# Two transformer layers on one core: q and k in two float32r parts on row halves of TensorE instead of three bfloat16 parts

## The chip, the cores and the metric

One core of a Trainium2 chip runs the whole kernel in one launch. The metric is device time in microseconds (us) from start to end of an execution; lower is better. Engine names: PE is TensorE, PEld its weight loads, DVE is VectorE, ACT is ScalarE, POOL is GpSimd, SP is SyncE, which issues the transfers.

## The reference

Input x has 4 sequences of 1024 tokens with 256 channels, in float32. Two layers follow each other, and each adds an attention and a feed-forward to x, both computed from the normalised x:

```
xn = layernorm(x)
x  = x + attention0(xn) + moe(xn)          # layer 0
xn = layernorm(x)
x  = x + attention1(xn) + linear(ln(xn))   # layer 1
```

Both attentions have 16 heads of 16 channels. Layer 0 adds biases, rotates q and k by position, and takes the softmax of q k / 4 over the keys up to the query. Layer 1 has no rotation; it multiplies q k by a 0/1 causal mask and takes the softmax over all 1024 keys, so a later key counts with score 0. The feed-forward of layer 0 routes each token to 2 of 32 slots of rank 16; that of layer 1 is one product with the signs of a weight matrix. The result must agree in float32, which is why q and k are handed to the score matmul in several short parts whose products are summed.

## The kernel before

The work is cut into 8 stages (STAGES, line 42), one sequence in one layer each, two sequences alternating. In a stage the tokens are normalised and transposed (lines 1130 to 1137), and q and k are projected in 8 units of 512 tokens by 128 channels (project, line 1139). In layer 0 a unit is then rotated, by ACT and POOL (lines 650 to 660 and 740 to 748) or at the start by DVE (line 935).

Each projected unit is split into three bfloat16 parts whose sum is the float32 value. ACT rounds the first part (line 782), POOL subtracts it (665), ACT rounds the second (787), POOL subtracts it into the third (672). The unit itself lies in one of two buffers (unit_slot, line 416). SP then copies the parts to QS and KS (send_stack, line 556): twice a stage, 12 transfers, in which every part comes to lie at the rows that Q_PARTS and K_PARTS (lines 25 and 26) give it. So 6 products of parts are summed in one matmul over 6 x 16 = 96 rows, head after head along the columns.

The scores are computed twice, for 4 groups of 4 heads in a stage. The first time (max_unit, line 1203) a matmul of 96 rows gives queries by keys, and DVE takes the row maxima (line 1049). A causal block gets -3e38 from a second matmul, identity by mask, over 128 rows (line 1214). split_maxima (line 1051) splits the negated maxima into three bfloat16 parts; PE transposes them, ACT copies them out, and one transfer puts them on three further rows of QS, beside which KS holds ones (ACT writes these at the start, line 712). The second time (scores, line 1222) a matmul of 99 rows gives keys by queries with the maximum already subtracted, again with a mask matmul on causal blocks (line 1239), and ACT takes the exponential into PT (line 816). A unit of MAXU or EXPU (line 66) fills at most one bank of 512 columns: up to four heads where a block is narrow. There are 38 of either in a group.

weighted_values (line 1242) multiplies PT by the values in float32, four heads at a time on four 32-column strips of the array. The outputs are transposed, scaled, transposed again and projected; the feed-forward matmuls, float32 too, are spread between (helper line 1111).

Every engine works through its own list of steps in order. A planner (plan, line 97, and run_plan) writes these lists out ahead: it knows a cost, a due time and the predecessors of each step, and puts the earliest next. Maxima are due about a group ahead of the exponentials. PSUM is held by four banks for everything in W_KINDS (used in turn), three for scores and one for the weighted values.

Of the kernel before, what the change touches and what calls it, by code (L numbers as in the profile page):

```python
# [5 lines left out]
F32 = mybir.dt.float32  # L6
BF16 = mybir.dt.bfloat16
# [4 lines left out]
P = 128  # L12
# [12 lines left out]
Q_PARTS = (0, 0, 1, 0, 2, 1)  # L25
K_PARTS = (0, 1, 0, 2, 0, 1)
KR = len(Q_PARTS) * DH
KM = KR + 3
# [6 lines left out]

STACK = sorted(((i, kind) for i in range(len(Q_PARTS)) for kind in range(2)), key=lambda s: (Q_PARTS, K_PARTS)[s[1]][s[0]])
STACK_TERM = [(Q_PARTS, K_PARTS)[kind][i] for i, kind in STACK]
# [8 lines left out]
def max_units():  # L46
    out = []
    for qb in range(NT):
        for seg in range(1 if qb < 4 else 2):
            w = BANK if seg == 0 and qb >= 4 else (qb % 4 + 1) * P  # L50
            n = min(BANK // w, GH)
            out += [(seg, qb, j, n, w, seg == 1 or qb < 4) for j in range(0, GH, n)]
    return out


def exp_units():
    out = []
    for half in range(2):
        for kb in range(4 * half + 4):
            w = BANK - max(kb - 4 * half, 0) * P  # L60
            n = min(BANK // w, GH)
            out += [(half, kb, j, n, w) for j in range(0, GH, n)]
# [34 lines left out]
def plan():  # L97
# [9 lines left out]
    mm = lambda cols, passes: cols * passes / 2.4 + 4 * passes  # L107
    dv = lambda cols: cols / 0.96 + 130
# [8 lines left out]
    job("dve", ("init", 0), 2400, 60e3, [("sp", ("weights", 1)), ("pool", ("third", 1, NW - 1))])  # L117
    job("pool", ("wmax",), 13000, 60e3, [("dve", ("init", 0))])
    for h in range(HEADS):
        job("act", ("ones", h), 1050, 50e3 + 3e3 * h, [("act", ("second", 0, 3))] + [("act", ("ones", h - 1))] * (h > 0))  # L120
# [4 lines left out]
    for k, (b, l) in enumerate(STAGES):  # L125
# [34 lines left out]
        for c in range(NW):  # L160
# [4 lines left out]
            slot = [("pool", ("third", k, c - 2))] if c > (1 if k else 5) else [("pool", ("third", k - 1, NW - 2 + c))] if k else []  # L165
            done = (emptier(("qk", k, c)), ("qk", k, c))
            if (k, c) in ROTATED:
                i = ROTATED.index((k, c))
                used = [("pool", ("rope",) + ROTATED[i - 1])] if i else [("dve", ("qk", 0, NW // 2 - 1))]
                job("act", ("swap", k, c, 0), 690, due, [("pe", ("qk", k, c))] + used)  # L170
                job("act", ("swap", k, c, 1), 690, due, [("pe", ("qk", k, c))] + used)
                job("act", ("qk", k, c), 690, due, [("act", ("swap", k, c, i)) for i in range(2)] + slot)
                job("pool", ("rope", k, c), 3850, due, [done])
                done = ("pool", ("rope", k, c))
            else:
                job(done[0], done[1], 3100 if l == 0 else ac(512), due, [("pe", ("qk", k, c))] + slot)
            job("act", ("first", k, c), 640, due, [done] + land)
# [1160 lines left out]
```

## Time and profile before

| | us |
|---|---|
| three timed runs | 1518.55, 1519.88, 1522.26 |
| median of them | 1519.88 |
| span of the profiled execution | 1518.4 |
| PE busy | 1450.5 |
| DVE busy | 1066.4 |
| ACT busy | 916.9 |
| POOL busy | 336.6 |

The span runs from the first to the last instruction of one profiled execution; its own time is known by this span only, and the median of the timed runs lies 1.5 us over it. Busy times of engines overlap. A PE record includes a fixed part in which the next matmul already runs, so a mean duration is more than what a matmul holds the engine for; the distance from one start to the next says that. The mean granted clock of PE was 0.984 of full speed.

### The profile page before, as it was taken

How to read it: one execution, taken by the hardware profiler on the slowest of the kernel's cores; microseconds unless marked ns; L12 is line 12 of the kernel's file. 1: busy time of each engine (PE TensorE's matmuls, PEld its weight loads, DVE VectorE, ACT ScalarE, POOL GpSimd, SP SyncE). 2: the span in 40 equal slices, each digit the busy share in tenths (PEclk: the TensorE clock that was granted, in tenths of full speed). 3: DMA queues.
4: the chain of work that ended last, by engine and by line, in shares of the span. 5: the costliest groups of instructions: out<-in, count | busy, mean ns of one | idle time of the engine just before them, and what ended most of it. 6: DMA issues, size and time to landing. Idle time of an engine off the chain costs nothing.

```text
span 1518.4 us, 27171 instructions
## 1 busy us (share of the span) xinstructions
PE 1450.5 (96%) x10398; PEld 814.2 (54%) x10398; DVE 1066.4 (70%) x2434; ACT 916.9 (60%) x1761; POOL 336.6 (22%) x303
## 2 busy tenths in 40 slices
PE   6799999999999999998999989999999999999997
PEld 4365455655457554654555645556554655457444
DVE  6957865778686778578667687477777678785851
ACT  3546656466665756566565565754757576664674
POOL 5333333030202202125140053500302130201000
PEclk9699999999999999999999999999999999999999
DMA  7221030300303030410300502103030300303000
GB/s 216 56 53 33 2 84 2 73 14 2 85 4 82 2 85 2 99 43 1 85 2 5 137 1 53 33 2 84 2 85 2 84 2 2 85 14 100 2 2 28
DMA packets 44096, 66.29 MB, mean 44 GB/s; under 512 B 7328, under 2 KB 18880, under 8 KB 43968
## 3 DMA queue, kind: packets, MB, share of 16 engines
q1 hardware_dynamic: 43968, 64.56, 17.8%
q8 instruction: 83, 1.36, 0.4%
q14 instruction: 45, 0.37, 0.1%
HBM read 9.23 MB, written 4.19 MB: 9 GB/s over the span
## 4 chain that ended last, share of the span: by engine, by line
PE 83%; DVE 9%; ACT 5%; issue 2%; POOL 1%; DMA 0%; ACTq 0%; DVEq 0%
PE WB L1111 25%; PE O L1258 16%; PE WB L1211 16%; PE ST L1236 14%; PE ST L1239 4%; PE WB L1214 3%; ACT PT L816 3%; DVE mxa L1049 2%; PE WB L1266 2%; DVE suffix L983 1%; PE WB L1136 1%; PE WB L1177 1%; DVE mxb L1049 1%; PE WB L1274 1%; DVE attn L1083 1%
## 5 line engine op out<-in xcount | busy, mean ns | idle before, releaser
L816 ACT ACTIVATE PT<-ST 128x512 f32<-128x512 f32 (+1 forms) x1216 | 625.0, 581 | 269.1 <-PE ST L1239 218.7
L1049 DVE TENSOR_REDUCE mxa<-WB 128x1 f32<-128x512 f32 (+3 forms) x864 | 528.4, 663 | 155.3 <-PE WB L1214 99.8
L1236 PE MATMUL ST<-QS,KS 99*128 99x512 bf16 (+3 forms) x1536 | 432.8, 329 | 18.8 <-ACT PT L816 14.2
L1211 PE MATMUL WB<-KS,QS 96*128 96x512 bf16 (+3 forms) x1536 | 432.1, 332 | 8.7 <-ACT proj L732 3.7
L1258 PE MATMUL O<-PT,Vaug 128*17 128x512 f32 (+3 forms) x3072 | 285.0, 489 | 4.7 <-ACT PT L816 4.0
L1049 DVE TENSOR_REDUCE mxb<-WB 128x1 f32<-128x384 f32 (+3 forms) x352 | 212.9, 635 | 48.1 <-PE WB L1214 47.6
L1236 PEld LDWEIGHTS ST<-QS,KS 99*128 99x128 bf16 x1536 | 146.7, 98 | 171.8 <-ACT PT L816 65.5
L1211 PEld LDWEIGHTS WB<-KS,QS 96*128 96x128 bf16 x1536 | 146.8, 98 | 145.7 <-DVE mxa L1049 31.5
L1214 PE MATMUL WB<-negmask,identb 128*128 128x128 bf16 x1024 | 198.9, 221 | 0.0
L1239 PE MATMUL ST<-negmaskT,identb 128*128 128x128 bf16 x1024 | 198.0, 220 | 0.0
L1258 PEld LDWEIGHTS O<-PT,Vaug 128*17 128x17 f32 x3072 | 70.4, 96 | 155.7 <-issue 102.4
L1214 PEld LDWEIGHTS WB<-negmask,identb 128*128 128x128 bf16 x1024 | 101.1, 99 | 32.3 <-issue 7.3
L665 POOL TENSOR_TENSOR proj<-proj,parts 128x512 f32<-128x512 f32 x60 | 69.2, 1157 | 216.8 <-ACT parts L782 216.8
L1239 PEld LDWEIGHTS ST<-negmaskT,identb 128*128 128x128 bf16 x1024 | 100.6, 98 | 28.3 <-issue 1.5
L647 POOL TENSOR_TENSOR x<-x,brow 128x512 f32<-128x512 f32 x32 | 42.1, 1314 | 311.5 <-DVE xn L932 311.5
L672 POOL TENSOR_TENSOR parts<-proj,parts 128x512 bf16<-128x512 f32 x60 | 69.5, 1162 | 49.3 <-ACT parts L787 49.3
L694 POOL TENSOR_TENSOR ev<-later_v,e_all 128x544 f32<-128x544 f32 x16 | 17.8, 1111 | 267.5 <-DVE attn L1083 219.8
L1111 PE MATMUL WB<-xT,w_k 128*128 128x512 f32 x128 | 65.5, 636 | 9.3 <-DVE Vaug L1041 8.8
L1111 PE MATMUL WB<-xT,w_q 128*128 128x512 f32 x128 | 62.1, 608 | 2.3 <-DVE mxa L1049 1.2
L1111 PE MATMUL WB<-w_u,xT 128*128 128x512 f32 x128 | 61.7, 607 | 0.0
L1111 PE MATMUL WB<-w_v,ghT 128*128 128x256 f32 x256 | 61.7, 384 | 0.0
L1111 PE MATMUL WB<-w_o,xn 128*128 128x256 f32 x256 | 60.6, 385 | 0.1
(148 smaller groups left out, 1440.0 us busy)
## 6 DMA issues: line engine op xcount, KB each, us to landing
QS<-parts SPq DMA_DIRECT2D x96, 256.0 KB, 4.5
KS<-parts SPq DMA_DIRECT2D x96, 256.0 KB, 4.6
x<-in_x SPq DMA_DIRECT2D x4, 1024.0 KB, 5.6
out<-x SPq DMA_DIRECT2D x8, 512.0 KB, 3.0
QS<-nmT SPq DMA_DIRECT2D x32, 24.0 KB
w_q<-in_w_q SPq DMA_DIRECT2D x2, 256.0 KB, 6.0
w_k<-in_w_k SPq DMA_DIRECT2D x2, 256.0 KB, 6.0
cos<-in_cos SPq DMA_DIRECT2D x1, 512.0 KB, 5.4
```

Source lines behind the costliest of these rows:

```text
L647: pool.tensor_tensor(xs, xs, row, ALU.add).then_inc(biased.sem, 1)
L665: pool.tensor_tensor(unit_slot(k, c), unit_slot(k, c), parts[:, 0, kind, hf * BANK:(hf + 1) * BANK], ALU.subtract).then_inc(rest1.sem, 1)
L672: pool.tensor_tensor(parts[:, 2, kind, tok], unit_slot(k, c), parts[:, 1, kind, tok], ALU.subtract).then_inc(part3.sem, 1)
L816: act.activation(PT[:, q % PT_SLOTS, j:j + n, 0:wd], src, ACT.Exp, scale=float(SCALE[STAGES[k][1]])).then_inc(exp_done.sem, 1)
L1049: dve.tensor_reduce(dst, bank, AX.X, ALU.max).then_inc(emptied, 1)
L1111: mm = pe.matmul(dst, lhsT, rhs, start=(i == 0), stop=(i == len(pairs) - 1))
L1211: mm = pe.matmul(bank[:, q * wd:(q + 1) * wd], QS[0:KR, h + qb * P:h + (qb + 1) * P], KS[0:KR, h + seg * BANK:h + seg * BANK + wd], start= ...
L1214: mm = pe.matmul(bank[:, (q + 1) * wd - P:(q + 1) * wd], identb[:, :], negmask[:, :], start=False, stop=True)
L1236: mm = pe.matmul(ST[:, o + i * wd:o + (i + 1) * wd], KS[0:KM, h + kb * P:h + (kb + 1) * P], QS[0:KM, h + q0:h + q0 + wd], start=True, stop ...
L1239: mm = pe.matmul(ST[:, o + i * wd:o + i * wd + P], identb[:, :], negmaskT[:, :], start=False, stop=True)
L1258: mm = pe.matmul(O[32 * j:32 * j + VA, BANK - cols:BANK], Vaug[:, kb, h * VA:(h + 1) * VA], PT[:, slot, j, 0:cols], start=(kb == 0), stop= ...
L1266: mm = pe.transpose(bank[:, n * P:(n + 1) * P], OT[:, t, n * P:(n + 1) * P], ident[:, :])
```

## The change

q and k are split into two parts instead of three, in the type float32r (four bytes an element, of which the kernel counts on 12 bits), and 3 products instead of 6 are summed: 3 x 16 = 48 rows, with two rows for the maxima 50. Even heads take rows 0 to 49 and odd heads rows 64 to 113 of QS and KS, two heads of a pair above each other in the same columns. A unit holds heads of one side only, at most two, and units alternate between the sides; there are 40 of either kind in a group. The causal mask of a unit is two matmuls over the 64 rows of its side, one for the lower 64 rows of the block and one for the upper, over all heads of the unit at once. The first part is written in place of the swapped half of the unit and the second in place of the unit, both in the tile that the transfers read (parts, 2 x 2 x 1024 float32), so the two unit buffers go. An evacuation of a projection therefore waits for the transfers of the stack before (parts_sent). The maxima are split in two, transposed in float32 and sent in two transfers, one for each side. The ones beside the keys come from two transfers instead of 16 activations. The planner's costs and predecessors follow.

```diff
-Q_PARTS = (0, 0, 1, 0, 2, 1)
-K_PARTS = (0, 1, 0, 2, 0, 1)
+Q_PARTS = (0, 0, 1)
+K_PARTS = (0, 1, 0)
 KR = len(Q_PARTS) * DH
-KM = KR + 3
+KM = KR + 2
+SIDE = P // 2
...
# max_units and exp_units
-            n = min(BANK // w, GH)
+            n = min(BANK // w, GH // 2)
...
+    sides = lambda n, cols, cut: n * max(110, cols / 4.8) + cut * (n * 40 + 30)
...
-                job("pe", ("max", k, g, i), mm(n * wd, 1) + 60 * n * diag, due, [("sp", ("stack", k, g // 2, NSTACK - 1))]
+                job("pe", ("max", k, g, i), sides(n, wd, diag), due, [("sp", ("stack", k, g // 2, NSTACK - 1))]
...
-        QS = sb("QS", [P, HEADS * T], BF16)
-        KS = sb("KS", [P, HEADS * T], BF16)
-        parts = sb("parts", [P, 3, 2, T], BF16)
+        QS = sb("QS", [P, PAIRS * T], F32R)
+        KS = sb("KS", [P, PAIRS * T], F32R)
+        parts = sb("parts", [P, 2, 2, T])
...
# send_stack
-                sp.dma_start(stack[row:KR:len(Q_PARTS), ot * HC * T:(ot + 1) * HC * T],
-                             parts[:, term, kind, :]).then_inc(turn.sem, 16)
+                sp.dma_start(stack[row:row + DH, ot * HC // 2 * T:(ot + 1) * HC // 2 * T].bitcast(F32),
+                             parts[side:P:2, term, kind, :]).then_inc(turn.sem, 16)
...
# POOL: the second part
-                pool.tensor_tensor(parts[:, 2, kind, tok], unit_slot(k, c), parts[:, 1, kind, tok],
-                                   ALU.subtract).then_inc(part3.sem, 1)
+                pool.tensor_tensor(part(1, k, c).bitcast(F32R), part(1, k, c), part(0, k, c), ALU.subtract).then_inc(part2.sem, 1)
...
# ACT: before a projection is evacuated
+            def parts_sent(k, c):
+                for turn in lane:
+                    if c >= NW // 2:
+                        act.wait_ge(*turn.upto(k, NSTACK // LANES))
+                    elif k:
+                        act.wait_ge(*turn.upto(k, 0))
...
# max_unit
-                for q in range(n):
-                    h = (g * GH + j + q) * T
-                    mm = pe.matmul(bank[:, q * wd:(q + 1) * wd], QS[0:KR, h + qb * P:h + (qb + 1) * P],
-                                   KS[0:KR, h + seg * BANK:h + seg * BANK + wd], start=True, stop=not diag)
-                    if diag:
-                        mm = pe.matmul(bank[:, (q + 1) * wd - P:(q + 1) * wd], identb[:, :], negmask[:, :], start=False, stop=True)
+                side = j % 2 * SIDE
+                for q in range(n):
+                    h = (g * GH // 2 + j // 2 + q) * T
+                    mm = pe.matmul(bank[:, q * wd:(q + 1) * wd], QS[side:side + KR, h + qb * P:h + (qb + 1) * P],
+                                   KS[side:side + KR, h + seg * BANK:h + seg * BANK + wd],
+                                   start=q == 0, stop=q == n - 1 and not diag)
+                if diag:
+                    cells = bank[:, 0:n * wd].rearrange("p (h k) -> p h k", h=n)
+                    rows = slice(side, side + SIDE)
+                    wide = lambda t: t.unsqueeze(1).broadcast_to([SIDE, n, t.shape[-1]])
+                    pe.matmul(cells[:, :, wd - P:wd], low_rows(side), wide(negmask[rows, side:side + P]), start=False, stop=False)
+                    mm = pe.matmul(cells[:, :, wd - SIDE:wd], high_rows(side), wide(negmask[rows, side:side + SIDE]),
+                                   start=False, stop=True)
...
# scores: the same with KM rows, the mask over 64 columns a head first and 128 second
```

## Rows read from the trace of the kernel before

**Rows 1.** The page's head: span, then busy us, share of the span, instructions.
```profile
span 1518.4 us, 27171 instructions
PE 1450.5 (96%) x10398; PEld 814.2 (54%) x10398; DVE 1066.4 (70%) x2434; ACT 916.9 (60%) x1761; POOL 336.6 (22%) x303
```
**Rows 2.** The page's chain that ended last, by engine and by line.
```profile
PE 83%; DVE 9%; ACT 5%; issue 2%; POOL 1%; DMA 0%; ACTq 0%; DVEq 0%
PE WB L1111 25%; PE O L1258 16%; PE WB L1211 16%; PE ST L1236 14%; PE ST L1239 4%; PE WB L1214 3%; ACT PT L816 3%; DVE mxa L1049 2%; PE WB L1266 2%; DVE suffix L983 1%; PE WB L1136 1%; PE WB L1177 1%; DVE mxb L1049 1%; PE WB L1274 1%; DVE attn L1083 1%
```
**Rows 3.** PE's groups by shape: count | busy us, mean ns | idle before.
```profile
L1211 PE MATMUL WB<-KS,QS 96*128 96x512 bf16 x768 | 271.6, 387 | 3.8 <-ACT proj L732 2.6 <-DVE mxa L1049 0.6
L1236 PE MATMUL ST<-QS,KS 99*128 99x512 bf16 x768 | 266.4, 384 | 13.9 <-ACT PT L816 10.8
L1214 PE MATMUL WB<-negmask,identb 128*128 128x128 bf16 x1024 | 198.9, 221 | 0.0
...
L1211 PE MATMUL WB<-KS,QS 96*128 96x384 bf16 x256 | 77.9, 331 | 2.8 <-DVE mxa L1049 1.6 <-ACT proj L732 1.1
L1111 PE MATMUL WB<-xT,w_k 128*128 128x512 f32 x128 | 65.5, 636 | 9.3 <-DVE Vaug L1041 8.8 <-DVE attn L1083 0.5
...
L1211 PE MATMUL WB<-KS,QS 96*128 96x256 bf16 x256 | 54.9, 275 | 1.9 <-DVE attn L1083 1.9
...
L1211 PE MATMUL WB<-KS,QS 96*128 96x128 bf16 x256 | 37.2, 222 | 0.1
```
**Rows 4.** PE's timeline in a stretch of scores: start us, us, then the group.
```profile
509.21 0.38 PE L1211 MATMUL WB<-KS,QS 96*128 96x512 bf16 x1
509.43 0.22 PE L1214 MATMUL WB<-negmask,identb 128*128 128x128 bf16 x1
509.49 0.38 PE L1211 MATMUL WB<-KS,QS 96*128 96x512 bf16 x1
```
**Rows 5.** Timelines of PE and its weight loads around line 1258, three places.
```profile
210.28 1.70 PE L1258 MATMUL O<-PT,Vaug 128*17 128x512 f32 x16
211.91 0.70 PE L1111 MATMUL WB<-xT,w_k 128*128 128x512 f32 x1
...
258.84 0.55 PE L1177 MATMUL WB<-ident,gh 128*128 128x128 f32 x3
...
506.56 0.59 PE L1111 MATMUL WB<-xT,w_k 128*128 128x512 f32 x1
507.08 1.91 PE L1258 MATMUL O<-PT,Vaug 128*17 128x512 f32 x16
...
507.08 0.13 PEld L1258 LDWEIGHTS O<-PT,Vaug 128*17 128x17 f32 x8 [0.76 <-ACT PT L816]
```
**Rows 6.** Timeline of the weight loads of the router.
```profile
23.36 3.54 PEld L1111 LDWEIGHTS WB<-w_r,xT 128*128 128x128 f32 x31 [0.24 <-issue]
```
**Rows 7.** PE's timeline: first stretch of scores, a change to a projection, last stretch.
```profile
53.05 0.22 PE L1211 MATMUL WB<-KS,QS 96*128 96x128 bf16 x1
...
505.16 0.22 PE L1239 MATMUL ST<-negmaskT,identb 128*128 128x128 bf16 x1
505.22 0.65 PE L1111 MATMUL WB<-xT,w_k 128*128 128x512 f32 x1
...
1502.54 0.23 PE L1236 MATMUL ST<-QS,KS 99*128 99x128 bf16 x1
```
**Rows 8.** Groups by shape of DVE, ACT and POOL that the change touches.
```profile
L1049 DVE TENSOR_REDUCE mxa<-WB 128x1 f32<-128x512 f32 x640 | 404.8, 682 | 81.0 <-PE WB L1211 54.6 <-PE WB L1214 25.9
L1049 DVE TENSOR_REDUCE mxa<-WB 128x1 f32<-128x384 f32 x128 | 65.0, 551 | 31.2 <-PE WB L1214 30.9
L1064 DVE CAST nmp<-mrest 128x32 bf16<-128x32 f32 x32 | 8.4, 261 | 1.1
L1065 DVE TENSOR_TENSOR nmp<-mrest,nmp 128x32 bf16<-128x32 f32 x32 | 6.2, 192 | 1.1
...
L816 ACT ACTIVATE PT<-ST 128x512 f32<-128x512 f32 x960 | 522.3, 603 | 232.7 <-PE ST L1239 183.5 <-PE ST L1236 45.6
L816 ACT ACTIVATE PT<-ST 128x384 f32<-128x384 f32 x256 | 112.0, 495 | 36.5 <-PE ST L1239 35.2
L787 ACT ACTIVATE parts<-proj 128x512 bf16<-128x512 f32 x60 | 37.9, 632 | 11.9 <-POOL proj L665 11.4
L782 ACT ACTIVATE parts<-proj 128x512 bf16<-128x512 f32 x60 | 37.3, 629 | 26.0 <-POOL proj L660 23.4 <-DMA QS<-parts 2.2
L712 ACT ACTIVATE KS<-cos 3x1024 bf16<-3x1024 f32 x16 | 16.0, 1044 | 0.2
...
L672 POOL TENSOR_TENSOR parts<-proj,parts 128x512 bf16<-128x512 f32 x60 | 69.5, 1162 | 49.3 <-ACT parts L787 49.3
```
**Rows 9.** The page's transfers: count, KB each, median us to landing.
```profile
KS<-parts SPq DMA_DIRECT2D x96, 256.0 KB, 4.6
```

More of the change, by code:

```diff
@@ L6 @@
 F32 = mybir.dt.float32
+F32R = mybir.dt.float32r
 BF16 = mybir.dt.bfloat16
@@ L50, in max_units @@
             w = BANK if seg == 0 and qb >= 4 else (qb % 4 + 1) * P
-            n = min(BANK // w, GH)
-            out += [(seg, qb, j, n, w, seg == 1 or qb < 4) for j in range(0, GH, n)]
+            n = min(BANK // w, GH // 2)
+            out += [(seg, qb, j, n, w, seg == 1 or qb < 4) for j in range(GH) if j < 2 or n == 1]
     return out
@@ L60, in exp_units @@
             w = BANK - max(kb - 4 * half, 0) * P
-            n = min(BANK // w, GH)
-            out += [(half, kb, j, n, w) for j in range(0, GH, n)]
+            n = min(BANK // w, GH // 2)
+            out += [(half, kb, j, n, w) for j in range(GH) if j < 2 or n == 1]
     return out
@@ L116, in plan @@
     job("dve", ("gate",), 600, 25e3, [("act", ("wz",))])
-    job("dve", ("init", 0), 2400, 60e3, [("sp", ("weights", 1)), ("pool", ("third", 1, NW - 1))])
+    job("dve", ("init", 0), 2400, 60e3, [("sp", ("weights", 1)), ("pool", ("rest", 1, NW - 1))])
     job("pool", ("wmax",), 13000, 60e3, [("dve", ("init", 0))])
-    for h in range(HEADS):
-        job("act", ("ones", h), 1050, 50e3 + 3e3 * h, [("act", ("second", 0, 3))] + [("act", ("ones", h - 1))] * (h > 0))
+    job("sp", ("keys",), 200, 40e3, [("sp", ("weights", 1))], 4000.0)
     job("dve", ("init", 1), 1200, 62e3, [("pool", ("wmax",))])
@@ L186, in plan @@
                 if n == STACK_TERM.index(term):
-                    need = need + [(("act", "act", "pool")[term], (("first", "second", "third")[term], k, 4 * ot + 3))]
+                    need = need + [(("act", "pool")[term], (("first", "rest")[term], k, 4 * ot + 3))]
                 job("sp", ("stack", k, ot, n), 1100, at(0.2) if ot == 0 else at(0.7), need, 3500.0)
@@ L414, in build, with part @@
         xT = sb("xT", [P, KC, T])
-        def unit_slot(k, c):
-            return PT[:, 0, c, :] if k == 0 and c < NW // 2 else proj[:, c % 2, :]
-        rope_b = sb("rope_b", [P, BANK])
-        proj = sb("proj", [P, 2, BANK])
+        def part(term, k, c):
+            kind, ot, hf = chunk(c)
+            return parts[:, term, kind, hf * BANK:(hf + 1) * BANK]
         gh = sb("gh", [P, 2, FF])
@@ L604, in load_weights @@
                     load_weight("rest", n)
[L606 removed]
+            run = {"load": load_x, "weights": load_weights, "keys": ones_below_keys, "stack": send_stack, "send": send_maxima, "store": store}
             for s in ORDER["sp"]:
@@ L747, in halves_exchanged @@
                 half = slice(at, at + P // 2)
-                act.activation(rope_b[to:to + P // 2, :], bank_of(("qk", k, c))[half, :], ACT.Identity, bias=bcol[half, kind, ot:ot + 1])
+                act.activation(part(0, k, c)[to:to + P // 2, :], bank_of(("qk", k, c))[half, :], ACT.Identity, bias=bcol[half, kind, ot:ot + 1])
             def values(k, i):
@@ L834, in attention_turned @@
                                ACT.Copy).then_inc(bank_empty["act"], 1)
-            run = {"wz": gate_exp, "ones": ones_below_keys, "sqrt": square_root, "xT": tokens_turned, "first": first_part, "second": second_part,
+            run = {"wz": gate_exp, "sqrt": square_root, "xT": tokens_turned, "first": first_part,
                    "moe": gates, "gT": hidden_turned, "e": later_scale, "exp": exponentials,
```

202 lines of the change are left out of this document (96 added, 106 removed).

## The prediction

> **What bounds the kernel now.** I read four views, in this order. The page's totals say that TensorE (PE) is busy for 96% of the span, VectorE (DVE) for 70% and ScalarE (ACT) for 60% [rows 1]. The chain of waits says the same of the path: 83% of it is PE, 9% DVE, 5% ACT, and lines 1211, 1214, 1236 and 1239, which the change rewrites, hold 37% [rows 2]. The groups by shape give what a column costs: from 128 to 512 columns a bf16 score matmul grows from 222 to 387 ns, 0.43 ns a column over a fixed 0.167 us that neighbours overlap [rows 3]. The timeline confirms it: 0.22 us after a 512-column matmul the next one starts, and 0.06 us after a mask [rows 4]. So a shorter matmul here shortens the kernel, as long as PE stays the longest engine.
>
> **Score matmuls.** There are 768 of 512 columns and 256 each of 384, 256 and 128 in either kind [rows 3]: 589,824 columns, 252 us, for both kinds 504 us. The change streams the same columns, but each matmul uses 64 of the 128 rows, and neighbours alternate between the halves. No row shows a row half at work. The nearest is the one place where matmuls share the array today, line 1258 on four column strips: 16 records of 512 columns in 1.91 us [rows 5], where one after another they would take 16 x 0.43 = 6.9. So strips of the array do overlap, fully. With float32r in one pass and both halves filled, 504 becomes 252 us. Weight loads push against that: float32 weights of 128 columns are loaded every 0.11 us (31 records in 3.54 us, though each streams 32 columns only) [rows 6]. If loads on the two halves queue behind each other, 3072 x 0.11 = 338 us. If they overlap, as the strips' loads do (eight within 0.13 us [rows 5]), only the 512 matmuls of 128 columns are held, by 0.055 us, half of it visible: 252 + 14 = 266. I take 300, between the two: **-204 us**, bounds -238 and -166.
>
> **Masks.** Now 2048 of 128 columns, 262,144 columns or 112 us. After: two per unit over 64 rows, 128 and 64 columns a head, so 2048 x 192 = 393,216 columns, 168 us, and 84 if the halves overlap: **-28 us**, +56 if they don't.
>
> **Ends of stretches.** PE works on scores and maxima in 428 stretches, counted in PE's whole timeline (first and last in [rows 7]), between projections, transposes and line 1258. At the end of each one half of the array runs dry. It lasts from nothing to a unit of 512 columns with its masks (0.27 us); I take half a 512-column matmul, 0.107: 428 x 0.107 = **+46 us**, bounds 0 and +116.
>
> **Changing the split of the array.** From bf16 scores to a projection there is no gap: mask at 505.16, projection at 505.22 [rows 7]. Into and out of line 1258 there is: 16 records end their stream at 210.28 + 1.70 - 0.167 = 211.81, and the projection starts at 211.91 [rows 5]; 0.10 us, 0.09 more than elsewhere. Today scores and projections share the undivided array; after the change the score matmuls use it in halves, so 262 passages from other work to scores and 269 back become changes of split (counted as above; line 1258's own 384 exist already). By the nearest row, 531 x 0.09 = **+48 us**; bounds 0, if halves and whole need no gap, and +48. The Trainium skill says it does cost (TensorEngine Tiling (Array Packing), Tiling Modes, Key Properties: going to another tiling mode drains the engine, going to another tile doesn't). Line 1258's 0.10 us agrees; that it holds between halves and the whole array no run here shows. By that rule the term is +48, without it 0.
>
> **First weights after a change of split.** They aren't loaded ahead: the projection's first record after line 1258 takes 0.70 us against 0.59 for one in mid-stream, three transposes 0.55 where 0.27 + 2 x 0.109 = 0.49 would do [rows 5]; so 0.06 to 0.105. For 428 starts of score stretches and 269 returns, at 0.08: **+55 us**, bounds 0 and +73.
>
> **Off the path.** The units of four 128-column heads become two of two: 64 more maxima (0.42 us by the line through 682 and 551 ns, so 2 x 0.42 - 0.69 = 0.155 each, +10 us on DVE) and 64 more exponentials (2 x 0.387 - 0.603, +11 us on ACT). Gone are two links of the split chain (261 + 192 ns x 32, -14 us on DVE), the second part and the ones (64 x 0.63 + 16, -57 us on ACT), the third part (-74 us on POOL) [rows 8]. DVE stays near 1062, ACT falls to about 871. PE hides all of it while it is longer: if DVE set the end, the first two would count in full. Splitting in place makes the evacuation of a projection wait for the transfers of the stack before; today the first part waits for them for 2.2 us in all [rows 8], so cover is ample: 0, and 16 x 4.6 us [rows 9] = 74 if ACT stood at every one, with the exponentials queued behind it. The stacks stay 12 transfers of 256 KB a round [rows 9]. The maxima go out in two transfers instead of one on the same queue, more than a group ahead of their use: 0. The stack's last transfers leave some 1.8 us sooner (0.63 + 1.16); on the path only before the first maxima, so I leave it out.
>
> **The sum.** -204 - 28 + 46 + 48 + 55 = -83 us of PE time. PE holds 83% of the chain, so 83% of it reaches the end: -69. What becomes late instead is DVE, whose maxima (0.68 us a 512-column unit [rows 8]) then wait less for PE, and the maxima's banks. 1518.4 - 69 = 1449; the median of the runs shown lies 1.5 us over the profiled span: **1451 us**, 4.5% faster.
>
> **Rivals.**
> (1) *Changes of split are free.* The two terms +48 and +55 fall away: -186 x 0.83 = -154, 1366 us. For it: no row shows halves beside the whole array. Against: all passages of line 1258 have the gap.
> (2) *Halves start in program order.* A unit's first mask must then have begun before the next unit, on the other half, may start. The 1024 units without a mask still gain 0.109 each (112 us); those with one gain only where the first mask is the narrow one (scores, 512 of 0.027 and 256 of 0.055, 28 us). In place of -204 and -28 stands -140, and -140 + 46 + 48 + 55 = +9: 1529 us. Against: on line 1258 every call leaves two records (1536 calls), and if a call's second had to start before the next call's first, two rounds of four would need 10 x 0.43 us, not 1.91 [rows 5]. The Trainium skill states such an order (TensorE: Matmul & The Clock Gate, Part 3, The mechanism: matmuls start and end strictly in program order). The row speaks against it for the records of float32 calls; whether it holds for whole instructions on row halves no run here shows.
> (3) *No factor of two, slower.* All rests on one pass in float32r. Rows with four-byte operands show none: projections need 2 x 0.43 for 512 columns, four times bf16, and float32 transposes 0.109 for 128, twice bf16 [rows 3, 5]. If float32r takes two passes, the halves only make up for it: score term 0, sum -28 + 149 = +121, all on the path: 1641 us. If the halves don't overlap at all: 0 + 56 + 149 = +205, 1725. The change loses from the point where the score matmuls cost 383 us, 1.5 passes.
>
> **Chances.** Forecast 0.52 (own range 1390 to 1500), (1) 0.15, (2) 0.13, (3) 0.20. Below 1350 there is only (1) with the weight loads overlapped too, some 0.04; above 1610 most of (3), some 0.15: range 1350 to 1610. A measurement of this kernel tells about 0.3% from no change. Faster: 0.52 + 0.15 and a little of (2), 0.70. Same: 0.05 around the passage between forecast and (2). Slower: (3) and some of (2), 0.25.
>
> **What would show it.** Score matmuls: 512-column starts about 0.11 us apart with the two halves overlapping, PE's busy time well under 1450. Masks the same. Changes of split: a gap of 0.10 us between a score matmul and a projection, and a first projection record of 0.70. Stretch ends: the last matmul of a stretch alone. Off the path: DVE about 1062, ACT about 871, and a chain in which DVE's share is above 9%. The prediction is wrong if 512-column starts are 0.2 us apart or more, if a masked unit costs as much as now, or if ACT's new waits for the stack appear in the chain.

## The result and the profile after

The changed kernel takes 1711.34 us (median of 4 runs, 1706.77 to 1716.49) against 1520.68 for the kernel before (1518.55 to 1522.26, 4 runs): ratio 1.126, 95% interval 1.123 to 1.128. It is 12.6% slower; 1451 was forecast, and the range ended at 1610. Executions in a slower state of the chip are left out of all comparisons; there was one, of e8.

The head of the page and the chain of waits of the changed kernel, to be held against [rows 1] and [rows 2]:

```profile
span 1710.3 us, 29166 instructions
PE 1588.1 (93%) x11422; PEld 921.7 (54%) x11422; DVE 1042.7 (61%) x2434; ACT 872.1 (51%) x1745; POOL 268.9 (16%) x240
...
PE 75%; DMA 12%; DVE 5%; ACT 5%; issue 1%; SPq 1%; ACTq 0%; DVEq 0%
PE WB L1096 23%; PE O L1261 16%; PE ST L1235 14%; PE WB L1203 12%; DMA KS<-parts 7%; DMA QS<-parts 3%; ACT PT L800 3%; PE ST L1242 2%; PE WB L1210 2%; PE WB L1269 2%; DVE mxa L1031 2%; PE ST L1241 2%; DVE xn L916 1%; DMA QS<-nmT 1%; PE WB L1277 1%
```

PE's busy time did not fall by 83 us, it rose by 138. DMA, 0% of the chain before, holds 12%, some 205 us; that is more than all of PE's idle time, which grows from 68 to 122 us, so that PE does other work in a good part of it. VectorE, which was to become late, holds less than before. What was forecast off the path came as forecast: DVE 1043 us (1062), ACT 872 (871).

PE's groups by shape after (count | busy us, mean ns | idle before), against [rows 3]:

```profile
L1203 PE MATMUL WB<-KS,QS 48*128 48x512 f32 x768 | 307.8, 505 | 0.5
L1235 PE MATMUL ST<-QS,KS 50*128 50x512 f32 x768 | 299.0, 487 | 27.0 <-DMA QS<-nmT 14.0 <-ACT PT L800 11.7
L1261 PE MATMUL O<-PT,Vaug 128*17 128x512 f32 x1536 | 216.0, 670 | 0.3 <-ACT PT L800 0.2
```

A 512-column score matmul is on record for 505 and 487 ns where it was 387 and 384. Line 1261, line 1258 of before, has not been touched and still went from 596 to 670 ns: something slows other work of PE too. The view of cores has a candidate, the mean granted clock:

```profile
core 0: 1710.3 us, clock 0.919
```

Before it was 0.984. Two levels occur, 1 and 0.5 (2.4 and 1.2 GHz), so the time at the low one is (1 - clock) x 2 x span: 277 us here, 49 before.

PE's timeline in a stretch of scores (start us, us, group), against [rows 4]:

```profile
908.97 0.48 PE L1235 MATMUL ST<-QS,KS 50*128 50x512 f32 x1
908.98 0.23 PE L1210 MATMUL WB<-negmask,unit 64*128 64x128 bf16 x1
909.05 0.19 PE L1211 MATMUL WB<-negmask,unit 64*128 64x64 bf16 x1
909.08 0.48 PE L1235 MATMUL ST<-QS,KS 50*128 50x512 f32 x1
909.29 0.20 PE L1241 MATMUL ST<-negmaskT,unit 64*128 64x64 bf16 x1
909.33 0.22 PE L1242 MATMUL ST<-negmaskT,unit 64*128 64x128 bf16 x1
909.36 0.47 PE L1235 MATMUL ST<-QS,KS 50*128 50x512 f32 x1
909.40 0.20 PE L1241 MATMUL ST<-negmaskT,unit 64*128 64x64 bf16 x1
```

The two halves do run at once: the matmuls of 908.97 and 909.08 are on different halves and start 0.11 us apart. They do not keep program order across halves: the third (909.36, the half of the first) starts before the mask of the second (909.40), which comes ahead of it in the program. On its own half the first is followed only 0.32 us later, by its mask at 909.29; in [rows 4] the mask follows a 512-column matmul after 0.22. The third follows the first after 0.39 us, masks included, where it took 0.28 before. So two units, one on each half, take 0.39 us here where they took 0.56: as long as both halves have work, the change gains, though less than a factor of two.

They often do not. Later in the same trace:

```profile
818.22 1.96 PE L1235 MATMUL ST<-QS,KS 50*128 50x512 f32 x4 [0.45 <-ACT PT L800]
```

These four lie on alternate halves and yet start 0.49 us apart, each just after an exponential of ACT has ended. I count a half as busy from the start of a record on it to its end less 0.167 us, with the halves taken from the program's order. Of the 739 us of score stretches (table below) both halves are then busy in 295, one alone in 344, neither in 100.

Around a change from scores to a projection:

```profile
554.16 0.22 PE L1242 MATMUL ST<-negmaskT,unit 64*128 64x128 bf16 x1
554.30 1.13 PE L1096 MATMUL WB<-w_o,xn 128*128 128x256 f32 x4
```

The mask ends its stream at 554.16 + 0.22 - 0.167 = 554.21 and the projection starts at 554.30; at the same kind of place in [rows 7] 0.06 us lay from start to start. Over PE's whole timeline the median gap is 0.097 us for 258 passages into score stretches and 0.097 for 240 back, against 0.004 and 0.006 before.

The transfers, against [rows 9] (count, KB each, median us to landing):

```profile
QS<-parts SPq DMA_DIRECT2D x96, 256.0 KB, 8.5
KS<-parts SPq DMA_DIRECT2D x96, 256.0 KB, 9.2
```

They land after about twice the time. Three steps of the chain of waits, where one wave of them ends after the other and nothing else runs on the chain (start us, us, what); PE has other work meanwhile and is busy in 25.3 of the 27 us from 1285 on:

```profile
1285.83 9.14 DMA KS<-parts
1294.98 9.68 DMA KS<-parts
1304.68 7.31 DMA QS<-parts
```

**Where the 192 us went.** PE's matmul records can be cut into stretches: score matmuls with their masks, line 1258 (1261) and everything else, and the gaps where one follows another. Summed over the spans of all kernels that appear below (us; the last column adds up the trace's records of the low level, which run on for some 2 us after the last instruction). What is missing to the span lies before PE's first matmul and after its last; in e5 that is 9 us more than in e1:

```
                     span    scores  1258/1261  other   gaps   low clock
before              1518.4     682      253      504      63      51
after               1710.3     739      284      535     136     278
e1_rows_apart       1657.5     712      288      525     116     230
e2_before_together  1619.9     734      259      545      64     157
e4_turned           1659.5     706      293      525     119     251
e7_planned          1674.7     747      290      507     113     297
e5_whole            1669.5     867      254      498      24      86
e8_one_half         2181.9    1108      379      567     112     909
e9_before_float32r  1675.8     895      255      505       4      64
e10_bf16_halves     1565.8     625      274      523     127     182
e3_no_masks         1613.8     629      307      531     130     285
e6_small_transfers  1634.7     702      281      518     117     193
```

After against before: +57, +31, +31 and +73, together 192. Forecast for the scores were -204 - 28 + 46 = -186, for the gaps +48; the first weights, +55, lie in records, 34 of them at starts of score stretches and 21 in the other work. For the rest nothing was forecast.

A score matmul in float32r has its record begin while the matmul ahead of it still runs: on the whole array (e5, e9) the median gap from other work into a score stretch is -0.08 us. So in these two kernels a part of the stretches' time is missing from the gaps, and only the sum of both columns compares.

### The profile page after: what moved, and what is told of

It is laid out like the page before. It is cut to its first block, busy times and chain, and to the rows that moved or that the text cites. A ratio compares the mean times of both kernels' runs of the same rounds, so it can differ in the third digit from the quotient of the medians.

```text
span 1710.3 us, 29166 instructions
## 1 busy us (share of the span) xinstructions
PE 1588.1 (93%) x11422; PEld 921.7 (54%) x11422; DVE 1042.7 (61%) x2434; ACT 872.1 (51%) x1745; POOL 268.9 (16%) x240
## 4 chain that ended last, share of the span: by engine, by line
PE 75%; DMA 12%; DVE 5%; ACT 5%; issue 1%; SPq 1%; ACTq 0%; DVEq 0%
PE WB L1096 23%; PE O L1261 16%; PE ST L1235 14%; PE WB L1203 12%; DMA KS<-parts 7%; DMA QS<-parts 3%; ACT PT L800 3%; PE ST L1242 2%; PE WB L1210 2%; PE WB L1269 2%; DVE mxa L1031 2%; PE ST L1241 2%; DVE xn L916 1%; DMA QS<-nmT 1%; PE WB L1277 1%
## 5 line engine op out<-in xcount | busy, mean ns | idle before, releaser
L800 ACT ACTIVATE PT<-ST 128x512 f32<-128x512 f32 (+2 forms) x1280 | 625.3, 562 | 397.6 <-PE ST L1242 308.4
L1203 PE MATMUL WB<-KS,QS 48*128 48x512 f32 (+3 forms) x1536 | 464.0, 430 | 55.3 <-ACT parts L729 41.8
L1235 PE MATMUL ST<-QS,KS 50*128 50x512 f32 (+3 forms) x1536 | 481.0, 418 | 30.0 <-ACT PT L800 14.2
L1203 PEld LDWEIGHTS WB<-KS,QS 48*128 48x128 f32 x1536 | 230.6, 195 | 205.6 <-issue 80.0
L1235 PEld LDWEIGHTS ST<-QS,KS 50*128 50x128 f32 x1536 | 240.9, 192 | 137.0 <-ACT PT L800 71.5
L1210 PE MATMUL WB<-negmask,unit 64*128 64x128 bf16 (+1 forms) x768 | 165.4, 255 | 0.0
L1242 PE MATMUL ST<-negmaskT,unit 64*128 64x128 bf16 (+1 forms) x768 | 164.9, 241 | 0.0
L1241 PE MATMUL ST<-negmaskT,unit 64*128 64x64 bf16 (+1 forms) x768 | 148.7, 216 | 0.0
L1211 PE MATMUL WB<-negmask,unit 64*128 64x64 bf16 (+1 forms) x768 | 134.2, 204 | 0.0
L1241 PEld LDWEIGHTS ST<-negmaskT,unit 64*128 64x128 bf16 x768 | 69.2, 97 | 48.5 <-issue 25.1
L1210 PEld LDWEIGHTS WB<-negmask,unit 64*128 64x128 bf16 x768 | 65.7, 98 | 41.3 <-issue 21.3
L1242 PEld LDWEIGHTS ST<-negmaskT,unit 64*128 64x128 bf16 x768 | 71.7, 101 | 0.0
```

The costliest lines, as they stand in the source:

```text
L800: act.activation(PT[:, q % PT_SLOTS, j:j + 2 * n - 1:2, 0:wd], src, ACT.Exp, scale=float(SCALE[STAGES[k][1]])).then_inc(exp_done.sem, 1)
L1203: mm = pe.matmul(bank[:, q * wd:(q + 1) * wd], QS[side:side + KR, h + qb * P:h + (qb + 1) * P], KS[side:side + KR, h + seg * BANK:h + seg ...
L1210: pe.matmul(cells[:, :, wd - P:wd], low_rows(side), wide(negmask[rows, side:side + P]), start=False, stop=False)
L1211: mm = pe.matmul(cells[:, :, wd - SIDE:wd], high_rows(side), wide(negmask[rows, side:side + SIDE]), start=False, stop=True)
L1235: mm = pe.matmul(ST[:, o + i * wd:o + (i + 1) * wd], KS[side:side + KM, h + kb * P:h + (kb + 1) * P], QS[side:side + KM, h + q0:h + q0 + w ...
L1241: pe.matmul(cells[:, :, 0:SIDE], low_rows(side), wide(negmaskT[rows, side + SIDE:side + P]), start=False, stop=False)
```

## The experiments

**e1: the transfers' rows apart.** After writes the 16 channels of one transfer into 16 rows next to each other; before wrote them 6 rows apart. e1 is the changed kernel with the rows 3 apart.

```diff
-stack, row = (QS, KS)[kind], side * SIDE + i * DH
+stack, row = (QS, KS)[kind], side * SIDE + i
-sp.dma_start(stack[row:row + DH, ...
+sp.dma_start(stack[row:side * SIDE + KR:len(Q_PARTS), ...
```

> The changed kernel with one edit: a part's 16 channels go to rows 3 apart on their side (side*64 + i, +3, +6, ...) instead of 16 rows next to each other. Same bytes, same matmuls, same order. Theory A (transfers): the stack transfers land in 8.5 to 9.2 us instead of 4.5 because their 16 destination rows lie next to each other; a round of 12 takes 26 us instead of 14, and PE stands still behind it (12% of the chain, about 205 us, is DMA) and restarts at the lower clock. Then landing falls to 4.5 to 6 us, the DMA share of the chain below 4%, the mean granted clock rises from 0.92 towards 0.98, and the time falls by 100 to 190 us to 1520 to 1610. Theory B (matmuls): the time went on PE itself, the transfers only fill waits that are there anyway: the time falls by less than 40 us. Theory C (the transfers are slow for another reason, the source of 64 partitions or the 4 KB pieces): landing stays over 8 us and the time stays at 1711.

Measured: 1658.16 us (1656.73 to 1663.06), ratio to before 1.091 (1.088 to 1.095); 53 us less than after, between what Theory A and Theory B had. The transfers land sooner:

```profile
QS<-parts SPq DMA_DIRECT2D x96, 256.0 KB, 6.7
KS<-parts SPq DMA_DIRECT2D x96, 256.0 KB, 7.1
```

DMA's part of the chain falls from 12% to 6%. The rows are one cause, and 137 us over before remain.

**e2: the same in the kernel before.** Only the rows of its transfers, from 6 apart to adjoining.

```diff
-sp.dma_start(stack[row:KR:len(Q_PARTS), ot * HC * T:(ot + 1) * HC * T],
+sp.dma_start(stack[row * DH:(row + 1) * DH, ot * HC * T:(ot + 1) * HC * T],
```

> The kernel before with one edit: each part's 16 channels go to 16 rows next to each other instead of rows 6 apart. Same bytes, same matmuls, same order. Theory A: landing of a stack transfer rises from 4.5 to 8.5 us or more and the time by 60 to 200 us over 1520. Theory C (pieces or source): landing stays 4.5 us and the time within 0.5% of 1520.

Measured: 1620.49 us (1614.77 to 1622.10), ratio 1.065 (1.062 to 1.068): +99 us by the rows alone, as Theory A had it. Its transfers and its chain:

```profile
QS<-parts SPq DMA_DIRECT2D x96, 256.0 KB, 8.7
KS<-parts SPq DMA_DIRECT2D x96, 256.0 KB, 8.9
...
PE 69%; DMA 17%; DVE 5%; ACT 5%; issue 2%; SPq 1%; POOL 1%; ACTq 0%; DVEq 0%
```

Same bytes, same count, same queue: which rows a transfer writes nearly doubles its time. The Trainium skill has a rule that would order the three cases (SBUF — State Buffer, Door 1: The DMA port swizzle: a transfer's rate goes by how many of 16 ports its partitions reach, four neighbouring partitions share a port, and 32 further on the same ports come again). By that map, counted out, rows 6 apart reach 13 or 14 ports, 3 apart within a half 8, adjoining ones 4; the landings of 4.6, 7.1 and 9.2 us stand in that order. That the ports are the reason no run shows, and from before to e1 the source changes too (64 rows instead of 128).

**e3: no masks.** e1 without its 3072 mask matmuls (the causal mask is left out).

```diff
-                if diag:
+                if False:
...
-                if cut:
+                if False:
```

> e1_rows_apart without the 3072 mask matmuls of lines 1210, 1211, 1241 and 1242 (the causal mask is left out, so the values are others). Theory 1: a mask costs its columns and, because it is short, also uncovers the float32r weight load of the next matmul on its side (0.107 us, 1536 times, two sides beside each other): 84 + 80 = 160 us under e1. Theory 2: only the columns, at most 84 us. Theory 3: PE no longer sets the end, masks fill waits: less than 30 us.

Measured: 1615.62 us (2 runs), ratio 1.063 (1.059 to 1.066), 42.5 us less than e1. The score stretches lose 83 us, about what the prediction had for the new masks (84), but not for that reason alone: a mask is also too short to hide the load of the weights behind it (e9), and without masks that wait goes too. The low clock grows from 230 to 285 us, and line 1261, the other work and the gaps take 39 back. The total is inside Theory 2.

**e4: the other half first.** e1 with the units of the maxima in the order of heads 1, 0, 3, 2.

```diff
-... for j in range(GH) if j < 2 or n == 1]
+... for j in (1, 0, 3, 2) if j < 2 or n == 1]
```

> e1_rows_apart with the maxima's units in the order odd, even, odd, even (scores' units stay even, odd), so that a unit of maxima and a unit of scores issued after each other tend to lie on different halves. In the changed kernel both halves are busy in 295 us of the score stretches and one alone in 344. Theory 1 (neighbours on the same half keep the other idle): the one-sided time falls by 60 us or more and the time by 30 to 80 us against e1. Theory 2 (the halves run dry at waits and stretch ends, the order of neighbours doesn't matter): within 10 us of e1.

Measured: 1652.57 us (1642.37 to 1661.19), ratio 1.087 (1.081 to 1.093): the same as e1 within what the runs scatter. The time in which one half alone is busy falls from 342 to 317 us, less than half of what Theory 1 asked for, and no difference in time is clear of the scatter.

**e5 and e8: the two halves, undone in two ways.** e5 is e1 with each score matmul over the rows of both halves, so on the whole array, one after the other; e8 is e1 with everything on the lower half.

```diff
# e5, each of the four operands; and one mask of 128 rows instead of two of 64
-QS[side:side + KR, ...]
+QS[0:SIDE + KR, ...]
# e8
-side = j % 2 * SIDE
+side = 0
```

> e1_rows_apart with the halves alone undone: the same float32r score matmuls, in the same order, but each reads its rows of both halves (112 or 114 rows, the 14 rows between them zeroed once), so that it holds the whole array; one mask matmul of 128 rows a unit instead of two of 64. The values leave the computation (a score is the sum of two heads', and the exponential's scale is 1e-6); columns, transfers and evictions are those of e1. Theory S (what two halves give by running at once is eaten by what the split costs: some 500 changes of split at 0.097 us, loads of weights that a short mask of another half doesn't cover, a clock that stays low for some 230 us): no changes of split inside the score work, low clock back under 100 us, and the time between 1560 and 1680 us, near e1's 1658. Theory G (two halves at once give the 200 us that was forecast, and the loss is elsewhere): the 291 us in which both halves are busy in e1 come back as time, 1750 to 1900 us.

> e1_rows_apart with every score matmul and mask on the lower half, none on the upper (odd heads' scores are computed from the even heads' rows, so their values leave the computation); count, order, columns and changes of split as in e1. Both theories: no two score matmuls at once, so the stretches of score work grow by what the overlap had saved. Theory G: by all of the 291 us in which both halves are busy in e1, 1850 to 1950 us. Theory S: a busier half hides its own loads and keeps the clock up, the growth is under 200 us, 1700 to 1850 us. The difference to e5_whole, which also runs one after the other but on the whole array, is the price of the split by itself: 45 us by the changes alone, over 100 us if masks and loads on a half cost more than that.

Measured: e5 1675.72 us (1671.25 to 1679.62), ratio 1.102 (1.099 to 1.105), inside Theory S, and 17.6 us above e1. Of these 9 lie before PE's first matmul (at 21.3 us, 12.3 in e1), where e5 clears the rows between the halves: two halves give some 9 us, no more. e8 2174.72 us (three runs, 2166.24 to 2183.59), ratio 1.428 (1.422 to 1.433), outside both theories: with half an array in use the clock does not stay up, it falls. The view of cores for e5 and for e8, and one window of e8 (us, busy us of PE, its weight loads, DVE, ACT and POOL, granted clock, DMA share, GB/s):

```profile
core 0: 1669.5 us, clock 0.974
```
```profile
core 0: 2181.9 us, clock 0.792
```
```profile
600.00:650.00 50.00, 50.00 (x210) 26.31 (x213) 20.17 (x39) 16.61 (x32) 0.00 (x0) 0.50 0.01 1
```

For these 50 us PE is busy all the time, and the clock stands at 0.50; it fell at 588 us. In the 28 us before, PE was busy all the time as well, and the clock went up and down (0.76 on average). e5 and e8 differ in the rows that score matmuls and masks use, in the masks' count and in the changes of split, which e5 does not have between scores and other work. The low clock lasts 909 us against 86. The changes of split are not the reason for that: e1 has the same ones and 230 us. The score stretches are 241 us longer, line 1261 and the other work, the same instructions in both, 125 and 69, and the gaps 88.

So e5 prices what e1 gains and pays. The score stretches fall by 155 us (867 to 712), though 46 us more of them are at the low clock: at full clock some 178 (155 + 46 / 2, an estimate). The gaps take back 92; some 22 of either number is the booking named under the table. Line 1261 and the other work take back 34 + 27. They are at the low clock for 68 and 23 us more, which accounts for 34 and some 12; the rest fits the first projection after a score stretch, whose record of 512 columns takes 0.70 us in e1 and 0.59 in e5. 155 - 92 - 61 = 2; with the 9 us ahead of PE's first matmul that is nearly all of the 12 between the spans.

**e6: hardly any transfer.** e1 whose stack transfers move one row of 4 KB each from the third stage on (so most scores are computed from old data; the expectation says 2 of 12 stages keep theirs, it is 2 of 8: 24 of 96 transfers of either kind).

```diff
+if k >= 2:
+    sp.dma_start(stack[row:row + 1, ot * HC // 2 * T:ot * HC // 2 * T + T].bitcast(F32), parts[side:side + 1, term, kind, :]).then_inc(turn.sem, 16)
+    return
```

> e1_rows_apart with the transfers into the stacks cut, from the third stage on, to one row of 4 KB each instead of 16 channels (same count, same queue, same waits; 2 of 12 stages unchanged; values leave the computation). Theory T (what is left over the kernel before is still mostly the wait for transfers and the low clock behind such waits): landing of QS and KS from about 7 to under 3.5 us, DMA's part of the chain from 6% to under 2%, and the time at 1530 to 1590 us. Theory S (the split of the array costs it, not the transfers): 1615 to 1650 us, and low clock still over 150 us.

Measured: 1638.97 us (1636.43 to 1639.90), ratio 1.078 (1.076 to 1.080): 19 us less than e1, as Theory S had it; 72 of the 96 transfers of either kind now land in 1.8 us, and DMA's part of the chain falls from 6% to 3%. After e1 little is left to gain at these transfers.

**e7: an order that knows the change of split.** The planner's two places (one shown), its costs of steps on half arrays, and one wait more on DVE ahead of the outputs.

```diff
+if e == "pe" and order[e] and split(step) != split(order[e][-1]):
+    start = max(start, clock[e] + 97.0)
```

> e1_rows_apart with a plan of the order that knows the change of split: a step on TensorE with another split than the one before it counts 97 ns later, and its costs are those of half arrays; some 554 changes between units of work in the plan instead of 882. Nothing is left out. If each change costs its 0.097 us and nothing is lost by the later start of other steps: 30 to 35 us faster than e1, 1622 to 1632 us. Rival (steps held back for a run of one split make VectorE's and ScalarE's work late, and the time goes where they wait): 1660 to 1720 us, with fewer changes all the same.

Measured: 1679.58 us (1676.34 to 1687.78), ratio 1.106 (1.102 to 1.110), 21 us slower than e1. Passages between scores and other work fall from 498 to 170, and yet the gaps stay where they were (116 to 113), the score stretches grow by 35 us, the low clock by 67, and DMA's share of the chain is 10% again. The time is the rival's; that the held-back steps are the reason fits, but no run separates them from the other edits.

**e9: the type alone.** The kernel before, whole array, same bytes and columns, its score matmuls reading float32r instead of bf16 (the operand as it comes out of a helper).

```diff
-QS = sb("QS", [P, HEADS * T], BF16)
+QS = sb("QS", [P, HEADS * T // 2], mybir.dt.float32r)
...
-QS[0:KR, h + qb * P:h + (qb + 1) * P]
+QS[0:KR, h // 2 + min(qb * P, BANK - P):h // 2 + min(qb * P, BANK - P) + P]
```

> The kernel before, on the whole array, with its 3072 score matmuls reading the same bytes of QS and KS as float32r instead of bf16: same count, columns, rows, order, masks, transfers and evictions; the values leave the computation (pairs of bf16 are read as one number, a later block starts at most at column 512 less its width, the exponential's scale is 1e-6, the ones beside the keys are half as many). Theory W (one pass, but the 0.107 us load of float32r weights isn't covered by the matmul before it: in e5_whole a 512-column matmul is followed by the next after 0.315 us, in the kernel before after 0.219): about 0.09 us for each of 3072, the stretches of score work grow by 180 to 280 us from 682, the time is 1690 to 1790 us. Rival (the type costs nothing by itself; what e5_whole lacks against the kernel before comes from units of two heads, masks after the matmuls of a unit, and transfers): 1510 to 1560 us.

Measured: 1678.50 us (1677.87 to 1678.66), ratio 1.104 (1.102 to 1.105): +159 us, 12 short of Theory W's interval and far from the rival's. A group of its weight loads by shape, then its timeline beside [rows 4]:

```profile
L1214 PEld LDWEIGHTS WB<-KS,QS 96*128 96x128 f32 x1536 | 298.4, 201 | 73.2 <-issue 45.0 <-DVE mxa L1049 10.4 <-ACT proj L732 4.5
```
```profile
1002.53 0.48 PE L1214 MATMUL WB<-KS,QS 96*128 96x512 f32 x1
1002.86 0.23 PE L1217 MATMUL WB<-negmask,identb 128*128 128x128 bf16 x1
1002.90 0.48 PE L1214 MATMUL WB<-KS,QS 96*128 96x512 f32 x1
1003.22 0.23 PE L1217 MATMUL WB<-negmask,identb 128*128 128x128 bf16 x1
1003.26 0.94 PE L1239 MATMUL ST<-QS,KS 99*128 99x512 f32 x3
```

One pass: 512 columns do not cost twice 0.22 us. But where a mask lies ahead of it, a 512-column matmul is followed after 0.32 to 0.33 us, not 0.22. The last line shows when this is so: three such matmuls in a row take 0.94 us, where three times 0.32 and the fixed 0.167 would be 1.13. Only the first, behind the mask, is long. From the end of what lies ahead on the same rows to the end of a 512-column score matmul (us, medians at full clock):

```
                                 whole array      one half
what lies ahead                 before    e9     e10   after
a mask of 64 columns               -       -    0.229  0.317
a mask of 128 columns            0.218   0.289  0.230  0.292
a mask of 256 columns              -       -    0.228  0.243
a score matmul of 512 columns    0.217   0.235  0.229  0.239
float32 work, split unchanged    0.218   0.235    -      -
a change of split                0.322   0.431  0.330  0.429
```

In bf16 (before, e10) it makes no difference what lies ahead, a change of split apart. In float32r it does, and the sizes fit one reading: a load takes the 0.107 us of [rows 6] and runs beside the matmul ahead for as long as that lasts. Behind 128 columns (0.055 us at 0.43 ns a column) 0.052 remain, behind 64 columns 0.079, behind 256 and more nothing; measured are 0.289 - 0.235 = 0.054, 0.317 - 0.239 = 0.078 and 0.243 - 0.239 = 0.004. Besides, each matmul takes 0.01 to 0.02 us longer than in bf16. With that taken off, a change of split leaves 0.09 uncovered (0.431 - 0.322 - 0.018). A load's record has grown from 98 ns to 201. No run varies the load by itself. So Theory W was right that loads come uncovered, and wrong that they do so behind every matmul.

Of e9's 158 us on PE, counted from the end of one record to the end of the next, 105 lie in the 1803 score matmuls behind a mask, 31 in the 2048 masks, 21 in the 428 score matmuls behind other work and 7 in the 841 behind another score matmul (the rest is -7). The score stretches grow by 213 us and the gaps lose 59; the two compare only together. The Trainium skill has two kinds of load (TensorE: Matmul & The Clock Gate, Weight-path perf modes — Fast Weight Load (FWL) and DoubleRow: loads of 128 weights are sped up unless the type is FP32); it does not name float32r, and the 98 and 201 ns fit if float32r counts as FP32 there.

**e10: the halves with bf16.** e1 reading the upper two bytes of each element as bf16 (q and k lose precision; the operand as it comes out of a helper).

```diff
-QS[side:side + KR, h + qb * P:h + (qb + 1) * P]
+QS[side:side + KR, h + qb * P:h + (qb + 1) * P].bitcast(BF16)[:, 1:2 * P:2]
```

> e1_rows_apart with its 3072 score matmuls reading the upper two bytes of each element as bf16 (every other two bytes, so the same bytes are passed over), on the same halves, with the same masks, transfers and order; q and k lose precision and the exponential's scale is 1e-6, so the values leave the computation. Theory W: the uncovered loads go, 3072 x 0.1 us shared by two halves, and the stretches of score work fall from 712 us to 540 to 620; the time to 1500 to 1580 us, more if the clock is low for longer than e1's 230 us. Rival (the half array itself is what holds the stretches, its type is not): stretches 680 to 720, time 1620 to 1670 us.

Measured: 1571.73 us (1565.15 to 1575.97), ratio 1.034 (1.030 to 1.038): 86 us less than e1, as Theory W had it. The score stretches fall to 625 us, a little above its interval. Even so two halves stay behind the kernel before: the scores gain 57 us on it, the gaps lose 64, line 1261 and the other work 21 + 19, with the clock low for 182 us. And the halves are no better filled: both are busy in 185 us of the 625, one alone in 315 (342 in e1), neither in 125. A half is busy for 343 us where e1 has 462: that is about what the type costs a half (the clock has a small part in it), and it is not why a half stands alone.

## Why the prediction was wrong

Step by step in medians, each step one run against the next: float32r on the whole array +159 (before to e9); two parts, units of two heads and joined masks, with their transfers, -3 (e9 to e5; several changes in one step, and 9 us of it are e5's later start); two halves -18 (e5 to e1, 9 of it the same start); adjoining rows +53 (e1 to after). Together +191.

- **Score matmuls, -204, and ends of stretches, +46: wrong, and the largest miss.** What failed is "With float32r in one pass and both halves filled, 504 becomes 252", with the ends of stretches as the only place where a half runs dry. One pass was right, and halves do run at once. But of after's 739 us of score stretches both halves are busy in 295, one alone in 344, neither in 100; as each half is busy for 467, that is 467 + 344 / 2 + 100. The forecast for the stretches was 682 - 204 - 28 + 46 + 34 = 530, with each half busy for 300 + 84 + 34 = 418. Of the 209 us between, 126 are one half alone (172 against 46), 49 the work on a half, of which up to 36 fit the low clock (half of its 113 us in these stretches, for the time a half is busy), and 34 neither half.
- **Where one half stands alone.** Of the 344 us, 158 lie at the starts and ends of the 409 stretches, or in the 50 that use one half only; counted by half that is 79, inside the bounds of 0 and 116. The other 186 lie within stretches, and the sum had no term for them. In some 87 of the 344 us and 87 of the 100 (a rough count from the semaphores) PE's next matmul waits for another engine, mostly ACT, or for a transfer, as at 818.22. For the rest no reason is shown: with bf16 one half is alone for 315 us (e10), without masks for 309 (e3), in another order for 317 (e4).
- **Weight loads, within the -204: wrong matmuls, right size by luck.** "only the 512 matmuls of 128 columns are held, by 0.055 us" leaves out what stands ahead of many score matmuls, a mask. In after 396 come behind a mask of 64 columns (0.08 us each), 527 behind one of 128 and 258 behind a score matmul of 128 (0.05 each); with 0.01 for each of 3072 that is some 51 us a half, and the 300 taken in place of 252 allowed 48. The rows that warned were there: [rows 4] has a score matmul 0.06 us behind a mask, and a load takes 0.107 in [rows 6].
- **Masks, -28:** not shown by themselves. The 83 us of e3 include the loads that masks leave uncovered.
- **Changes of split, +48: right.** 498 x 0.097 = 48, where before had 0.004 and 0.006 us. All gaps together are 53 us longer in e1 than in before; in after 73, with waits in them.
- **First weights, +55: right in size.** The first score matmul of 512 columns after a change of split has a record of 0.50 us against 0.40 behind another score matmul, the first projection 0.70 against 0.59 in e5: 0.10 each, 0.08 forecast.
- **"The stacks stay 12 transfers of 256 KB a round", 0: wrong.** Count and size stayed, the rows did not: 53 us from e1 to after. The in-place split adds waits to it: ACT's idle time at the evacuations of projections that ended with a transfer is 35 + 41 us in after (21 + 13 in e1), near the bound of 74 that I set aside. It is not shown that all of it reaches the end:

```profile
L744 ACT ACTIVATE parts<-WB,bcol 64x512 f32<-64x512 f32 x56 | 38.2, 682 | 70.0 <-DMA QS<-parts 34.9 <-PE WB L1096 34.5
L733 ACT ACTIVATE parts<-WB 128x512 f32<-128x512 f32 x32 | 19.0, 595 | 72.7 <-DMA QS<-parts 40.9 <-PE WB L1096 31.7
```

- **The clock: no term at all.** Work at the low clock takes twice its time, so half of the low time that a kernel has beyond another's is what it pays: after some 114 us against before (half of 277 - 49), e1 some 90 against before and 72 against e5. These are upper estimates from the granted clock, as they take all of that time to be on the path, and they are contained in the items above.
- **Off the path:** DVE and ACT within 2%; PE never became short enough for VectorE to set the end. Within score stretches the next matmul waits for ACT or DVE all the same.
- **Rivals:** (1) fell with the gaps; (2) with the timeline, where a half starts ahead of the program's order; (3) named 1641 and 1725, either side of what came, but by two passes or no overlap, and neither is so: right sign, wrong mechanism, so that its nearness is luck.

Open: why one half stands alone in those 186 us beyond the waits that the trace names; and what of the half arrays lowers the granted clock. That work on one half lowers it is shown by e8 against e5 and e1; no run varies how much of the array is used, or for how long. In e1 and after waits are a rival: in e2, which has no half arrays and waits for its transfers, the low clock grows from 51 to 157 us. Nor is it shown by itself how the 53 us of the adjoining rows divide into waits and the clock behind them (278 us low in after, 230 in e1). No run pointed to a version faster than the kernel before: type, halves, order and transfers, each tried alone or undone, all left it above 1520.

## What to carry over

Before replacing bf16 by a four-byte type on TensorE, look at what lies between one matmul and the next, load included: here a matmul in float32r streamed nearly as fast, but its load of 0.107 us was hidden only as long as the matmul ahead of it lasted, and short masks stood ahead of many. Before splitting the array, ask what keeps both parts supplied: a factor of two in the streaming gave some 9 us, as one half was alone for longer than both worked together. Count the passages between halves and the whole array (0.097 us each, both ways), and watch the granted clock, which slows the work that was not touched. And a transfer is not kept by keeping its bytes and count: look at which rows it writes.

## What was not expected of the hardware

- Transfers of 256 KB within the on-chip memory land in 4.6 us with their 16 rows 6 apart, 7.1 with rows 3 apart, 9.2 (8.9 in e2) with adjoining rows.
- A load of 128 columns of float32r weights delays its matmul by what is left of 0.107 us when the matmul ahead has ended: 0.08 us behind a mask of 64 columns, 0.05 behind one of 128, nothing behind 256 or more, 0.09 behind a change of split.
- With PE busy throughout, the granted clock was 0.50 for 50 us on end where only half of the rows were used for scores; over the whole kernel 909 us at the low clock against 86 with the score matmuls on all rows.
